# Recurrent memory: the change of the memory formed negated, head by head

### What does this kernel compute?

```python
def step(carry, seg):
    mem, z = carry
    qq, kk, vv = seg
    sigma_q = jax.nn.elu(qq) + 1.0
    ...
    att_mem = sigma_q @ mem / (sigma_q @ z)
    sigma_k = jax.nn.elu(kk) + 1.0
    delta = vv - sigma_k @ mem / (sigma_k @ z)
    mem_new = mem + jnp.einsum('bhsk,bhsv->bhkv', sigma_k, delta)
    z_new = z + sigma_k.sum(axis=-2, keepdims=True).transpose(0, 1, 3, 2)
    att = beta * att_mem + (1.0 - beta) * att_dot
    out = att.reshape(Bsz, SEG, H * DV) @ Wo
    return ((mem_new, z_new), out)
```

### Which lines change?

For segments 1 to 6 the multiply by the reciprocal and the subtraction from `v`, two operations over two heads each with a semaphore between them, become one `scalar_tensor_tensor` per head that gives `read / z - v`, the negated change. The first segment's copy becomes a multiply by -1, the constant column becomes -1, and the update subtracts the product from the memory. The semaphore `tmp_ready` goes.

```diff
@@ change(n, s) @@
-                        nc.vector.tensor_copy(delta[0][half, hs, 0:DK], v[n.par][half, 0, hs, :]).then_inc(delta_ready, 1)
+                        nc.vector.tensor_scalar(delta[0][half, hs, 0:DK], v[n.par][half, 0, hs, :], -1.0, None, ALU.mult).then_inc(delta_ready, 1)
                         continue
                     dve.wait_ge(d_ready, n.upto(2 * NREAD, 2 * (s - 1) + p + 1))
                     nc.vector.reciprocal(rd[:, hs], region(DK, WB)[:, hs, 0]).then_inc(rd_ready, 1)
                     if s == NUPD:
                         continue
                     dve.wait_ge(rd_ready, n.upto(2 * NREAD, 2 * (s - 1) + p + 1))
-                    nc.vector.tensor_tensor(delta[s % 2][half, hs, 0:DK], region(0, DK, half)[:, hs, :], rd[half, hs].unsqueeze(2).broadcast_to([SEG, 2, DK]),
-                                            ALU.mult).then_inc(tmp_ready, 1)
-                    dve.wait_ge(tmp_ready, n.upto(2 * (NUPD - 1), 2 * (s - 1) + p + 1))
-                    nc.vector.tensor_tensor(delta[s % 2][half, hs, 0:DK], v[n.par][half, s // 2, hs, :], delta[s % 2][half, hs, 0:DK],
-                                            ALU.subtract).then_inc(delta_ready, 1)
+                    for h in (2 * p, 2 * p + 1):
+                        last = nc.vector.scalar_tensor_tensor(delta[s % 2][half, h, 0:DK], region(0, DK, half)[:, h, :], rd[half, h:h + 1],
+                                                              v[n.par][half, s // 2, h, :], ALU.mult, ALU.subtract)
+                    last.then_inc(delta_ready, 1)
@@ update(n, s) @@
-                    nc.vector.tensor_tensor(mem[:, hs, :], region(0, WB)[:, hs, :], mem[:, hs, :], ALU.add).then_inc(mem_ready, 1)
+                    nc.vector.tensor_tensor(mem[:, hs, :], mem[:, hs, :], region(0, WB)[:, hs, :], ALU.subtract).then_inc(mem_ready, 1)
@@ prologue() @@
-                    nc.vector.memset(delta[n][khalf(n), :, DK:WB], 1.0)
+                    nc.vector.memset(delta[n][khalf(n), :, DK:WB], -1.0)
```

More of the change, by code:

```diff
@@ L1249, in recur_layer1 @@
         pt_psum, pt_ready, bt_psum, bt_ready = (t.sem(n) for n in ("pt_psum", "pt_ready", "bt_psum", "bt_ready"))
-        d_ready, rd_ready, tmp_ready, delta_ready, read_done, u_ready, mem_ready = (
-            t.sem(n) for n in ("d_ready", "rd_ready", "tmp_ready", "delta_ready", "read_done", "u_ready", "mem_ready"))
+        d_ready, rd_ready, delta_ready, read_done, u_ready, mem_ready = (
+            t.sem(n) for n in ("d_ready", "rd_ready", "delta_ready", "read_done", "u_ready", "mem_ready"))
         am_psum, at_ready, out_psum, acc_ready, stored = (
```

### What does the profiler show before the change?

The page is one execution under the profiler, slowest core; times in us unless marked ns, Lnnn a source line. Parts: engine busy times, 40 slices in busy tenths (PEclk is TensorE's granted clock), DMA queues, the critical chain, the costliest instruction groups (busy, mean ns, idle before and its releaser), DMA issues.

```text
span 3027.9 us, 50790 instructions
## 1 busy us (share of the span) xinstructions
PE 2586.3 (85%) x17764; PEld 1891.7 (62%) x17764; DVE 1989.8 (66%) x6055; ACT 1713.1 (57%) x3749; POOL 808.7 (27%) x891
## 2 busy tenths in 40 slices
PE   4888499999999345299999899999999999999997
PEld 2444133334333234177787788888888888888886
DVE  3232577777776178868888776666666666666664
ACT  2443377777777122166666666665666666656663
POOL 3666265521212365211111111111111111111111
PEclk9999699999999666599999999999999999999999
DMA  2444455643331454221111211011101011010100
GB/s 83 134 152 133 132 178 189 187 134 109 110 108 45 152 188 161 93 103 57 39 57 60 81 47 39 21 38 55 44 22 38 22 36 66 20 39 20 38 12 10
DMA packets 137544, 246.20 MB, mean 81 GB/s; under 512 B 23504, under 2 KB 96720, under 8 KB 132176
## 3 DMA queue, kind: packets, MB, share of 16 engines
q1 hardware_dynamic: 123344, 215.18, 21.9%
q0 software_dynamic: 13952, 27.82, 3.0%
HBM read 158.42 MB, written 84.49 MB: 80 GB/s over the span
## 4 chain that ended last, share of the span: by engine, by line
PE 37%; DVE 10%; ACT 7%; issue 3%; DMA 0%; POOL 0%; SPq 0%; DVEq 0%; POOLq 0%
PE ps L1439 10%; PE ps L1533 7%; PE ps L1516 6%; PE ps L1493 4%; PE ps L1504 4%; DVE m_delta L1762 3%; DVE m_delta L1759 2%; PE ps L1474 2%; PE ps L1523 2%; DVE m_sk L1725 2%; ACT m_eq L1615 1%; ACT m_kT L1612 1%; PE ps L1461 1%; ACT m_at L1638 1%; ACT m_pr L1628 1%
## 5 line engine op out<-in xcount | busy, mean ns | idle before, releaser
L786 DVE CUSTOM_DVE_ANT_0 a_masked<-ps,a_behind 128x128 bf16<-128x128 f32 (+3 forms) x1024 | 446.8, 488 | 139.6 <-PE ps L672 137.9
L1439 PE MATMUL ps<-m_xT,m_wqk 128*128 128x512 f32 x1536 | 422.2, 411 | 13.0 <-DVE m_mask_b L1934 10.8
L758 ACT ACTIVATE a_p<-ps 128x1024 f32<-128x1024 f32 (+2 forms) x384 | 338.2, 882 | 149.7 <-PE ps L697 147.9
L1392 POOL TENSOR_TENSOR m_pr<-m_pr,m_prec 128x512 f32<-128x512 f32 x128 | 133.3, 1041 | 932.9 <-DVE m_prec L1735 932.9
L1646 ACT ACTIVATE m_am<-ps,m_rd 64x128 f32<-64x128 f32 x896 | 263.2, 357 | 122.3 <-DVE m_rd L1755 119.9
L1516 PE MATMUL ps<-m_delta,m_kn 128*128 128x129 f32 x1792 | 265.6, 284 | 54.8 <-DVE m_delta L1762 36.5
L1439 PEld LDWEIGHTS ps<-m_xT,m_wqk 128*128 128x128 f32 x1536 | 271.5, 190 | 60.5 <-DVE m_mask_b L1934 11.0
L672 PE MATMUL ps<-a_k,a_q 96*128 96x128 bf16 (+3 forms) x1024 | 232.7, 309 | 85.8 <-DVE a_rowmax L786 46.8
L1516 PEld LDWEIGHTS ps<-m_delta,m_kn 128*128 128x128 f32 x1792 | 239.0, 191 | 106.7 <-DVE m_delta L1762 71.4
L1770 DVE TENSOR_TENSOR m_mem<-ps,m_mem 128x258 f32<-128x258 f32 x448 | 187.1, 426 | 149.5 <-PE ps L1516 140.9
L1533 PE MATMUL ps<-m_wo,m_at 128*128 128x256 f32 x1024 | 244.3, 392 | 2.1 <-DVE m_at L1778 2.1
(11 more groups left out here) (248 smaller groups left out, 5018.1 us busy)
## 6 DMA issues: line engine op xcount, KB each, us to landing
m_xT<-xt_dram SPq DMA_DIRECT2D x32, 1024.0 KB, 4.8
parts<-p_part SPq DMA_DIRECT2D x192, 128.0 KB
a_q<-parts SPq DMA_DIRECT2D x64, 192.0 KB
a_k<-parts SPq DMA_DIRECT2D x64, 192.0 KB
values<-p_v SPq DMA_DIRECT2D x16, 544.0 KB, 4.7
a_v<-values SPq DMA_DIRECT2D x64, 136.0 KB
outs<-a_o POOLq DMA_DIRECT2D x256, 34.0 KB
a_q<-parts SPq DMA_DIRECT2D x64, 128.0 KB
```

The lines of the kernel that those rows point to most:

```text
L758: nc.scalar.activation(pt[u % 2][:, h0:h0 + n, START[k]:START[k + 1]], src, ACT.Exp, scale=float(HD) ** -0.5).then_inc(exp_done, 1)
L786: last = nc.vector.tensor_tensor_reduce(masked[:, to:to + wide], ps[:, 4 + at % 2, h * wide:(h + 1) * wide], behind[:, S - wide:S], 1.0, - ...
L1439: last = nc.tensor.matmul(ps[:, bank, :], weights, x, start=(c == 0 and n == 0), stop=(c == KC - 1 and n == 2))
```

### How fast was the old version?

| what | value |
| --- | --- |
| profiled execution, own time | 3,029.7 us |
| its span in the profile | 3,027.9 us |
| TensorE busy, whole span | 2,586.3 us (85%) |
| VectorE busy, whole span | 1,989.8 us (66%) |
| ScalarE busy, whole span | 1,713.1 us (57%) |
| TensorE busy from 1,330 to 3,027 us (the recurrence) | 1,600.92 of 1,697 us, granted clock 0.99 to 1.00 |
| VectorE busy in that stretch | 1,181.00 us |
| share of that stretch's chain of waits: VectorE lines 1762 and 1759 | 4.8% and 4.3% |

### What was predicted before the run?

The prediction took the gain to be bounded by TensorE's real waits for the change of the memory, 71.1 us by weight loads and 36.5 us by matmuls. It took 25 us off 3,030 us, giving 3,005 us, range 2,984 to 3,022.

### What happened to the run time?

Change in run time: -1.6%.

The changed kernel takes 2,981.07 us (median of 5 runs, 2,978.17 to 2,987.03) against 3,028.24 us for the kernel before on the same chips: a ratio of 0.9844, 95% interval 0.983 to 0.9857. That is 47 us faster. The forecast was 25 us, and its range ended at 2,984: the direction was right, the size was not.

What follows compares the result with a forecast made beforehand.

Steps and rivals of the forecast that it cites:

- TensorE's waits for the change: In the recurrence, TensorE stood waiting for the change of the memory: 71.1 us by weight loads, 36.5 us by matmuls.
- the 9.1%: Share of the recurrence that the chain of waits puts on the two VectorE operations the change replaces.
- 0.64 us were forecast for the two heads of a pair: New VectorE operations: 0.28 us to the second's start plus 0.36 us for one of 128 columns.
- 92 us less work for VectorE: Over 384 pairs of heads VectorE was to lose about 92 us of work.
- the update's swapped operands and the multiply in place of the copy: In the changed kernel these, with the constant, should cost what they did before.
- the old pair's two operations and two gaps of 0.03 us: Kernel before, per pair: 0.43 + 0.42 us and two gaps, some 0.88 us from reciprocal's end to finished change.
- 127 waits longer by 0.12 us each: If small operations do not overlap, second pairs come 0.12 us later and 127 waits grow to about 3,040 us.
- about 0.3 us each can go: 127 x 0.3 = 38 us counted by weight loads, 71 x 0.3 = 21 us counted by matmuls: Of TensorE's waits for the change, mean 0.56 us, about 0.3 us each was to go; 25 us were taken.
- the second pair 0.48 us sooner: In the recurrence, the new form was to save 0.24 us for the first pair, 0.48 us until the second is ready.
- The 71.1 us of the weight loads: TensorE's time waiting for the change of the memory in the recurrence, counted in 127 waits by its weight loads.
- The way to the other side: Two small VectorE operations do not overlap, about 0.47 us each: a pair takes 0.94 against 0.88; slower by over 0.2%: 0.06.

### Why was the prediction off by half?

The change gained 47 us because, in two of the eight steps of each window, TensorE had stood waiting for the second pair's change of the memory, and that wait is gone: step 1 of a window went from 6.40 to 5.38 us and step 3 from 5.87 to 5.35, 1.54 us in a window of 52.63, and 32 windows make 49. Nearly half a microsecond in each of the two steps is the shorter way from the read to the finished change; the other 0.57 us of step 1 is a collision with GpSimd, which had slowed the old subtraction.

The forecast took the gain to be bounded by TensorE's waits for the change, not by the 9.1% that the chain of waits gave to the two VectorE operations, and that was right. With the new form in steps 1 and 3 alone the kernel kept 44 of the 47 us. With a useless reduction behind each step's change, so that VectorE was busy 1,969 us instead of 1,889, it kept 45 (the reduction cost 0.7 us in each of windows 2 to 7, where VectorE has other work, and nothing in windows 10 to 29). With the negation alone, in two operations, it kept none (ratio 1.0004).

The new operation's size was right: 0.64 us were forecast for the two heads of a pair, and the trace has 0.63; 92 us less work for VectorE were forecast, and it was 101. That the update's swapped operands and the multiply in place of the copy cost nothing was right too (423 against 426 ns, and 278 ns for either). Two slips of the working changed little: the old pair's two operations and two gaps of 0.03 us add up to 0.91 us and not 0.88, and 127 waits longer by 0.12 us each would make 3,045 us and not 3,040.

The step that failed is "about 0.3 us each can go: 127 x 0.3 = 38 us counted by weight loads, 71 x 0.3 = 21 us counted by matmuls", of which 25 us were taken. The two stops of a window gave 1.02 and 0.52 us, 0.77 on average, and not 0.3. Three things were wrong in the term.

- **The wait removed was longer in step 1.** The prediction priced each old pair of heads at 0.88 us by one pair of a quiet step, which made the second pair 0.48 us sooner. In step 1 the second pair's subtraction took 0.99 us instead of 0.42, because GpSimd's addition of 0.72 us ran at the same time (0.99 us in each of the 29 windows in which both met, 0.42 in the other three); the mean of all 384 subtractions, 479 ns, said that some were slow. The new operation, which takes its first operand from PSUM, takes 0.36 us there as in step 3. In the kernel before, with GpSimd's addition moved away from step 1, that step took 5.83 us instead of 6.40. In the changed kernel the same move leaves step 1 at 5.38 us. So 0.57 of step 1's 1.02 us are the contention that is gone. It is gone in 23 of the 29 windows, 23 x 0.57 = 13 us. In the six windows 2 to 7 GpSimd's addition now meets an operation of the spline on VectorE, which takes 0.92 us instead of 0.43, and step 1 is 0.49 us longer for it. The Trainium skill, in "SBUF — State Buffer", section "Who interferes with whom", says that a VectorE instruction with two inputs in SBUF contends with a GpSimd instruction that reads SBUF, and that one with at most one input there, outside the two-port modes, does not. The trace agrees: 0.99 against 0.42 us for the first kind, and 0.36 us with and without GpSimd for the new operation, whose first input is in PSUM.
- **The waits vanished whole, and did not shrink by a mean.** The same two waits come back in each window, by the matmuls 0.76 us idle in step 1 and about 0.22 in step 3 (0.32 in windows 2 to 7). A second pair that is ready 0.57 us sooner in step 3 (2.27 to 1.70 us after the first reciprocal) and 1.13 us sooner in step 1 (2.83 to 1.70) removes both. A smaller cut would have shortened them only: with GpSimd's addition moved and the old operations kept, step 1's stop fell from 0.76 to 0.19 us.
- **A stop of TensorE costs more than its idle time.** In step 1 the trace counts 0.76 us idle, and the step became 1.02 us shorter; in step 3 0.22 and 0.52. In step 1 the missing quarter of a microsecond is recorded as busy: the last product before a stop is drawn for its full 0.27 us, though the next would have begun 0.11 us after it, and the first after the stop delays its follower to 0.21 us instead of 0.11. The matmuls had 71 such stops and have 6; 65 of a quarter of a microsecond make about the 15 us by which the busy time of those matmuls fell. The 71.1 us of the weight loads erred to the other side: with the old form kept in steps 2, 4, 5 and 6, 26.6 us of such waits stayed, and the kernel was about 3 us slower.

Put together from the step lengths with and without the change, and with and without GpSimd's addition in step 1: the shorter way gives 0.45 us of step 1 (0.57 in windows 2 to 7) and 0.52 us of step 3 (0.57 there), 33 us over 32 windows; the contention gives 13 us. That is 46 of the recurrence's 48. What is left, some gains in step 6 of the first windows and differences of a microsecond or two between executions at the start and the end, was not taken apart.

The way to the other side, small operations of 0.47 us each, did not occur: two take 0.63 us together.

### What carries over to other kernels?

Where an engine is nearly full, look up where in the period its few real stops lie, and price the change stop by stop; a stop that recurs in each window gives what the change takes off it, up to its whole length, and a mean over all waits says neither. An operation whose mean lies well over its median (0.48 and 0.42 us here) has a cause worth finding before it is replaced: here the neighbour on GpSimd was over a quarter of the gain, and where another operation took the slow one's place in time, the neighbour slowed that one instead. Two waits of one kind should be read with both counts, the matmuls' and the weight loads': here they were a floor and a ceiling, 36.5 and 71.1 us around a gain of 48. That they always are is not shown.

### What did the runs show of the hardware?

- Two VectorE operations of 64 x 128 in a row, from PSUM with a scalar from a tile, take 0.60 to 0.63 us together: 0.34 to 0.36 us each, the second starting 0.27 us after the first.
- A VectorE subtraction of 64 x 256 with both inputs in SBUF takes 0.42 us alone, 0.48 where a GpSimd copy from SBUF is still running, and 0.99 to 1.00 where it starts 0.01 us behind a GpSimd addition of 0.72 us. A VectorE operation of the spline with two inputs, 128 x 256, took 0.92 us where it started 0.08 us behind that addition and 0.43 without it. GpSimd's multiply before the addition took 0.93 us beside the old operations and 0.74 beside the new.
- TensorE's matmul instructions of 129 columns in fp32 start 0.11 us after one another in a row (eight take 1.05 us, the last one drawn for 0.27); a stop between them cost 0.26 us beyond the 0.76 us of idle time that the profile shows in step 1, and 0.30 beyond 0.22 in step 3.
